# First attention: the subtraction of the second maxima, the running sum and the order of the blocks

## The chip, the cores and the metric

The kernel runs on one core of a Trainium2 chip. The time is that of one execution on the device, in microseconds (us), from runs of the same program. The core has five engines that run their own queues in order and wait for one another through semaphores: TensorE (PE, its weight loads are listed as PEld), VectorE (DVE), ScalarE (ACT), GpSimd (POOL) and SyncE (SP, which issues the transfers).

## The reference, cut to what matters

An audio tower of two layers over 16 sequences ("batches") of 255 tokens, kept as 256 rows, with 64 features. The change touches the first attention of the first layer alone: eight heads of eight features, causal, with a distance effect between two softmaxes. For each head:

```
scores = q @ k.T / sqrt(8)                      # 256 x 256, causal mask
p_     = softmax(masked scores)                 # the first softmax
distcum, disttotal = cumsum(p_), sum(p_)        # along the keys
dist   = sqrt(max((disttotal - distcum) * |i - j|, 0))
effect = clip(exp(-softplus(gamma) * dist), 1e-5, 1e5)
p      = softmax(masked scores * effect)        # the second softmax; row 0 is set to 0
out    = (p @ v) @ out_w.T + out_b
```

Before it come the tokenizer and the projections to q, k and v; after it a slice attention, a window attention and a mixture of experts, none of which the diff changes.

## The kernel before

**Blocks.** A batch has 256 queries and eight heads. They are cut into 16 blocks: block j holds queries 16j to 16j+15 of all eight heads on the 128 partitions, and along its columns the 16(j+1) keys that a causal query can see (`SPAN[j]`). All blocks of a batch lie packed in one row of 2176 columns (`PACKED`): 15, 0, 14, 1, 13, 2, 12, 3 make its first half and 11, 4, 10, 5, 9, 6, 8, 7 its second (`OFF`, `PARTS`). Products of queries and keys go to PSUM in five groups, `BANKS` (line 42), each in one of two banks in turn: a group can be computed when the group two before it has been read. `ORDER` is the order in which blocks are computed, masked and exponentiated.

**The work on one batch**, with the engine and the function:

1. `scores` (TensorE, line 709): 16 products; TensorE's rows count two records for each.
2. `masked_scores` (VectorE, 909): reads a block from PSUM, adds the causal mask, keeps it in `S` with the row's extreme in `top1`. One signal (`top_ready`) for each group.
3. `exponentials` (ScalarE, 806): 16 activations, a group as soon as it is masked; one signal, `e_ready`, after the last.
4. `running_sums` (VectorE, 918): one scan over all 2176 columns from the back, started anew at each block's last key by the table `no_reset`; then reciprocals of the sums (922 to 924). `distances` (928): a product with the table of distances.
5. `roots` (ScalarE, 816) and `effects` (821, 824): logarithm, square root and effect.
6. `scaled_scores` (VectorE, 936 to 942): effect times `S` into `Z`, in two halves, then the second maxima `top2` by a reduction and a small scan (942).
7. The shift, `Z` less the second maximum into `S2`: blocks 0 to 7 on VectorE in `shifted_scores` (952, eight operations of 16 to 128 columns, signal `s2_short`), blocks 8 to 15 on GpSimd in `shift` and `step` (881, eight operations, the first of 1152 columns, with the signals `s2_mid` and `s2_ready`).
8. `transposes` (TensorE, 721) in three thirds: the first reads the short blocks (`s2_short`), the second and third what `s2_mid` and `s2_ready` announce. `probabilities` (ScalarE, 842) takes the exponential of each third.
9. `weighted_values` (TensorE, 737), `inverse_sums` (ScalarE, 831, 833), `heads_outputs` (VectorE, 961, writes `oT`), `projection` (TensorE, 747), `added` (VectorE, 965).

**The order of the work** is written out by hand. Each engine has one step per batch that mixes stages of neighbouring batches. VectorE's step for b: `scaled_scores(b-1)`, `masked_scores(b+1)`, `shifted_scores(b-1)`, `running_sums(b+1)`, `heads_outputs(b-2)`, `distances(b+1)`, `added(b-2)`. TensorE's: first half of `weighted_values(b-2)`, scores of groups 2 to 4 of b+1, second half of the values, transposes of two thirds of b-1, `projection(b-2)`, transposes of the last third, scores of groups 0 and 1 of b+2. ScalarE's: `roots(b)`, `exponentials(b+1)`, `inverse_sums(b-2)`, first third of `probabilities(b-1)`, `effects(b)`, the other two thirds. GpSimd has the shift alone. Batches 0 and 1 and the last two are written out apart, in the blocks at the end; there the next stage's first steps and measurements stand between. Among them `ffn_prepare` clears one row of a tile (line 1241) once a transfer of zeros into it has landed, with `shifted(14)` behind it in VectorE's queue.

Two waits matter below: `scaled_scores` writes `Z` and so waits for the shift of the batch before (`s2_ready`), and GpSimd starts a batch when `top2` is there and all three thirds of the batch before are transposed.

Of the kernel before, what the change touches and what calls it, by code (L numbers as in the profile page):

```python
# [6 lines left out]
P = 128  # L7
B = 16
# [24 lines left out]
ALU = mybir.AluOpType  # L33
# [4 lines left out]
QB = P // H  # L38
NQ = ROWS // QB
SPAN = [QB * (j + 1) for j in range(NQ)]  # L40

BANKS = [[15, 14, 0], [13, 12, 4], [11, 10, 8], [9, 7, 6, 5], [3, 2, 1]]
IN_BANK = {j: sum(SPAN[k] for k in bank[:bank.index(j)]) for bank in BANKS for j in bank}
# [3 lines left out]
PACKED = PAIR * (NQ // 2)  # L47
# [57 lines left out]
def bcast(ap, shape):  # L105
    return ap.to_broadcast(shape)


def build(nc, x_chunks, weights, packed_tables, out):
    cols, _ = weight_columns()  # L110
    top = ExitStack()
    with top:
# [533 lines left out]
        def attention_stage(ctx):  # L646
# [21 lines left out]
            s_ready, top_ready = Signal("s_ready", NB), Signal("top_ready", NB)  # L668
            e_ready, log_ready, root_ready, te_ready, y_used = Signal("e_ready"), Signal("log_ready"), Signal("root_ready"), Signal("te_ready", 2), Signal("effects_used")
            s2_ready, s2_mid, s2_short, t_ready, p_ready = Signal("s2_ready"), Signal("s2_mid"), Signal("s2_short"), Signal("t_ready", 3), Signal("p_ready", 3)  # L670
# [126 lines left out]
            def scalar(act):  # L797
                a = nc.scalar

                def exponentials(b, u):  # L800
                    act.wait_ge(y_used.sem, y_used.done(b, before=2))
                    for n, bank in enumerate(BANKS):
                        act.wait_ge(top_ready.sem, top_ready.done(b, n))
                        for j in bank:
                            k = ORDER.index(j)
                            last = a.activation(  # L806
                                Ex[:, u, OFF[j]:OFF[j] + SPAN[j]], S[:, u, OFF[j]:OFF[j] + SPAN[j]], ACT.Exp,
                                bias=top1[:, u, k:k + 1], scale=-1.0)
                    last.then_inc(e_ready.sem, 1)

# [51 lines left out]
            def gpsimd(pool):  # L862
# [21 lines left out]
                def step(b, u, there):  # L884
                    pool.wait_ge(y_used.sem, y_used.done(b))
                    pool.wait_ge(t_ready.sem, t_ready.done(b, before=1))
                    wait_apart(pool)
                    shift(range(HALF, NQ), range(0, HALF + 1))
                    for first, signal in ((HALF, s2_mid), (LONG, s2_ready)):
# [7 lines left out]
            def vector(dve):  # L897
# [16 lines left out]
                def running_sums(b, u):  # L914
                    st = Steps(dve, scale_steps, 2, b)
                    dve.wait_ge(e_ready.sem, e_ready.done(b))
                    dve.wait_ge(root_ready.sem, root_ready.done(b, before=2))
                    st.link(v.tensor_tensor_scan(  # L918
                        Ex[:, u, 0:PACKED][:, ::-1], no_reset[:, ::-1], Ex[:, u, 0:PACKED][:, ::-1],
                        0.0, ALU.mult, ALU.add))  # L920

# [8 lines left out]
                def scaled_scores(b, u):  # L930
                    st = Steps(dve, shift_steps, 4, b)
                    dve.wait_ge(s2_short.sem, s2_short.done(b, before=1))
                    dve.wait_ge(s2_ready.sem, s2_ready.done(b, before=1))
# [10 lines left out]
                    st.end()  # L944

                def shifted_scores(b, u):
                    dve.wait_ge(y_used.sem, y_used.done(b))
                    dve.wait_ge(t_ready.sem, t_ready.done(b, 0, before=1))

                    def shift(j):  # L950
                        at = OFF[j] // QB
                        return v.tensor_scalar(S2[:, WIDE_OFF[j]:WIDE_OFF[j] + SPAN[j]], Z[:, OFF[j]:OFF[j] + SPAN[j]],  # L952
                                               top2[:, at:at + 1], None, ALU.subtract)

                    for j in range(HALF):
                        shift(j).then_inc(s2_short.sem, 1) if j == HALF - 1 else shift(j)

# [10 lines left out]
                def step(b, u, there):  # L968
                    if there(-1):
                        scaled_scores(b - 1, 1 - u)  # L970
                    if there(1):
                        masked_scores(b + 1, 1 - u)
                    if there(-1):
                        shifted_scores(b - 1, 1 - u)
                    if there(1):
# [30 lines left out]
                def keep_mix():  # L1006
                    dve.wait_ge(fw_tensor, 3)
                    v.tensor_copy(mix_w[0:D1].rearrange("p (k h) c -> p k (h c)", k=2),
                                  psum[0:D1, BANK_MIX:BANK_MIX + 2, 0:HP * D1]).then_inc(fw_vector, 1)
                return step, masked_scores, scaled_scores, shifted_scores, running_sums, distances, heads_outputs, added, \  # L1010
                    keep_small, keep_wide, keep_mix

            signals = [y_ready1, s_ready, top_ready, e_ready, log_ready, root_ready, te_ready, y_used, s2_ready, s2_mid,
                       s2_short, t_ready, p_ready, pv_ready, inv_ready, o_ready, y_done, h_added]
# [831 lines left out]
        with nc.Block() as block:  # L1846
# [161 lines left out]
            def _(dve):  # L2008
                st = Steps(dve, ln_steps)
                attn, masked, scaled, shifted, running_sums, distances, heads_outputs, added, \  # L2010
                    keep_small, keep_wide, keep_mix = attn_vector(dve)
# [13 lines left out]
                masked(2, 0)  # L2025
                shifted(0, 0)
                running_sums(2, 0)
# [6 lines left out]
                ffn_prepare()  # L2034
                shifted(B - 2, 0)
                heads_outputs(B - 3, 1)
# [3 lines left out]
                added(B - 3, 1)  # L2040
                shifted(B - 1, 1)
                ffn_norm(1, 1)
# [142 lines left out]
```

## Time and profile before

| | |
|---|---|
| median of 3 runs | 847.26 us (847.05 to 851.98) |
| the profiled execution | 852.05 us, with a span of 849.9 us from its first to its last instruction |
| busy in the span | TensorE 713.9 us (84%), VectorE 689.5 (81%), ScalarE 557.6 (66%), GpSimd 178.9 (21%) |
| mean granted clock of TensorE | 0.910 |
| the scan of the running sums, line 918 | 16 times, 75.1 us |
| the shift on GpSimd, line 881 | 128 operations, 62.6 us |
| steps of the first attention | from about 104 us (first mask) to about 455 us (last `added`) |

In a timeline a row gives the start and the time of consecutive instructions of one engine and line, the engine, line and operation, the tiles written and read, the shape of the first and how many there are (x8); in brackets stands the idle time of the engine ahead of it and what ended it. A busy engine at high share is not by that the bound: of an idle engine one asks what it waited for.

### The profile page before, as it was taken

The page shows a single profiled execution, that of the slowest core. Times are in us where ns is not written, and L with a number is a line of the kernel's source. Part 1 is how long each engine was busy: PE and PEld are TensorE (multiplying, and loading weights), DVE is VectorE, ACT ScalarE, POOL GpSimd, SP SyncE. Part 2 cuts the span into 40 slices and gives each one's busy share as a digit, 9 for nine tenths or more (in the row PEclk, how much of TensorE's full clock was granted, in tenths as well). Part 3 has the DMA queues.
Part 4 walks back from the last instruction along what each step waited for, and adds up shares of the span by engine and source line. Part 5 has one row for each costly group of instructions (what it writes and reads, how often), then busy time and mean ns, then how long its engine had stood idle before and what let it go on. Part 6 is the DMA issues. An engine that isn't in the chain of part 4 may idle for free.

```text
span 849.9 us, 17925 instructions
## 1 busy us (share of the span) xinstructions
PE 713.9 (84%) x5382; PEld 586.4 (69%) x5382; DVE 689.5 (81%) x2175; ACT 557.6 (66%) x1300; POOL 178.9 (21%) x243
## 2 busy tenths in 40 slices
PE   7999873787778788777778899999888989879997
PEld 5887663676677777667665677777665666568887
DVE  4777578999999999989886778888756888878884
ACT  2667456888988989988933666666645666635442
POOL 2112101111111111221213121111114555500000
PEclk8999985899988989998789999999978999969998
DMA  4405000001100000000021000000000000000001
GB/s 148 151 25 211 3 9 6 3 8 9 8 7 7 7 7 6 6 6 3 4 59 38 2 1 0 0 0 0 1 1 1 0 0 1 1 1 2 0 0 50
DMA packets 55670, 16.80 MB, mean 20 GB/s; under 512 B 51344, under 2 KB 53520, under 8 KB 54864
## 3 DMA queue, kind: packets, MB, share of 16 engines
q1 hardware_dynamic: 55632, 16.34, 8.2%
q8 instruction: 19, 0.31, 0.1%
q14 instruction: 19, 0.16, 0.1%
HBM read 6.89 MB, written 1.05 MB: 9 GB/s over the span
## 4 chain that ended last, share of the span: by engine, by line
PE 40%; DVE 25%; issue 11%; ACT 9%; POOL 2%; DVEq 1%; ACTq 0%; POOLq 0%
DVE Ex L918 8%; PE psum L709 5%; PE psum L1071 3%; ACT Ex L806 3%; PE psum L1664 3%; PE psum L1089 3%; PE psum L1138 3%; PE psum L737 3%; DVE least L939 2%; DVE S L909 2%; DVE Z L936 2%; PE psum L1389 2%; DVE Hd L1792 2%; PE psum L1104 2%; PE psum L1408 2%
## 5 line engine op out<-in xcount | busy, mean ns | idle before, releaser
L709 PE MATMUL psum<-QK,Qd 128*128 (+12 forms) x512 | 101.4, 358 | 30.0 <-DVE top L909 30.0
L709 PEld LDWEIGHTS psum<-QK,Qd 128*128 128x128 f32 x512 | 94.2, 236 | 41.6 <-DVE top L909 29.8
L881 POOL TENSOR_TENSOR S<-Z,top 128x16 f32<-128x16 f32 (+3 forms) x128 | 62.6, 526 | 273.4 <-DVE top L942 273.4
L737 PE MATMUL psum<-PT,Vm 128*128 128x128 f32 (+1 forms) x512 | 95.2, 343 | 5.5 <-ACT PT L842 3.2
L806 ACT ACTIVATE Ex<-S,top 128x256 f32<-128x256 f32 (+15 forms) x256 | 80.2, 396 | 16.4 <-DVE top L909 16.2
L737 PEld LDWEIGHTS psum<-PT,Vm 128*128 128x128 f32 x512 | 79.0, 200 | 12.3 <-issue 4.8
L816 ACT ACTIVATE Ex<-Ex,scale 128x256 f32<-128x256 f32 (+15 forms) x256 | 78.1, 398 | 11.3 <-DVE Ex L928 11.3
L909 DVE CUSTOM_DVE_ANT_0 S<-psum,causal 128x256 f32<-128x256 f32 (+15 forms) x256 | 61.5, 295 | 21.4 <-PE psum L709 18.3
L918 DVE TENSOR_TENSOR_SCAN Ex<-tables_sb,Ex 128x2176 f32<-128x2176 f32 x16 | 75.1, 4692 | 3.0 <-ACT Ex L806 2.8
L721 PE MATMUL psum<-W,S 128*128 128x128 f32 x384 | 58.0, 312 | 8.3 <-DVE S L952 8.1
L842 ACT ACTIVATE PT<-psum 128x1024 f32<-128x1024 f32 x48 | 48.4, 1017 | 17.8 <-PE psum L721 17.1
L721 PEld LDWEIGHTS psum<-W,S 128*128 128x128 f32 x384 | 52.7, 166 | 10.7 <-DVE S L952 8.6
L1229 POOL TENSOR_TENSOR Wn<-Wn,winv 128x1024 f32<-128x1024 f32 x16 | 30.4, 1902 | 131.7 <-DVE winv L1264 131.6
L747 PE MATMUL psum<-out_wb,oT 128*128 128x64 f32 x64 | 13.4, 347 | 44.3 <-DVE oT L961 44.3
L205 PE MATMUL psum<-fill_x,fill_w 128*128 128x512 bf16 x120 | 42.6, 411 | 2.0 <-DVE fill_x L271 2.0
L747 PEld LDWEIGHTS psum<-out_wb,oT 128*128 128x128 f32 x64 | 11.5, 254 | 47.4 <-issue 47.4
L1508 POOL TENSOR_TENSOR Kd<-Kw,W 128x1024 f32<-128x1024 f32 x16 | 30.5, 1906 | 58.2 <-ACT Kw L1481 45.3
L936 DVE SCALAR_TENSOR_TENSOR Z<-Ex,S 128x1088 f32<-128x1088 f32 x32 | 39.7, 1278 | 0.0
L939 DVE TENSOR_REDUCE least<-Z 128x68 f32<-128x1088 f32 x32 | 39.5, 1271 | 0.0
L928 DVE SCALAR_TENSOR_TENSOR Ex<-Ex,tables_sb 128x2176 f32<-128x2176 f32 x16 | 38.6, 2410 | 0.0
L1389 PE MATMUL psum<-Kd,Qw 128*128 128x512 f32 x64 | 35.3, 678 | 1.5 <-DVE Aw L1540 1.5
L824 ACT ACTIVATE Ex<-Ex 128x1088 f32<-128x1088 f32 x32 | 33.8, 1104 | 0.5
(276 smaller groups left out, 1723.8 us busy)
## 6 DMA issues: line engine op xcount, KB each, us to landing
tables_sb<-tables SPq DMA_DIRECT2D x1, 2176.0 KB, 8.3
chunks<-x_chunks SPq DMA_DIRECT2D x16, 128.5 KB, 2.1
Qd<-S SPq DMA_DIRECT2D x2, 1024.0 KB, 4.9
Vm<-S SPq DMA_DIRECT2D x2, 1024.0 KB, 4.6
Qd<-QK SPq DMA_DIRECT2D x128, 8.0 KB
W<-weights SPq DMA_DIRECT2D x1, 1842.0 KB, 12.5
Vm<-V SPq DMA_DIRECT2D x32, 32.0 KB, 2.3
out<-h_all SPq DMA_DIRECT2D x1, 768.0 KB, 3.6
```

The source lines that it names most:

```text
L709: last = t_.matmul(psum[:, (u * NB + n) % 2, at:at + SPAN[j]], Qd[:, u, j].rearrange("p h q -> p (h q)"), QK[:, bass.ds(b * ROWS, SPAN[j]) ...
L721: last = t_.transpose(psum[:, 2 + 2 * ((3 * u + c) % 2) + n // 4, (n % 4) * P:(n % 4 + 1) * P], S2[:, at:at + P], ident)
L737: last = t_.matmul(psum[:, 6 + u, kb * P:ROWS], vm[kb], mine, start=(h == 0 and kb == 0), stop=(h == H - 1 and kb == 0), skip_group_check= ...
L806: last = a.activation(Ex[:, u, OFF[j]:OFF[j] + SPAN[j]], S[:, u, OFF[j]:OFF[j] + SPAN[j]], ACT.Exp, bias=top1[:, u, k:k + 1], scale=-1.0)
L816: last = a.activation(at, at, ACT.Ln, scale=scale[:, u, k:k + 1])
L842: a.activation(mine, psum[:, bank:bank + 2, :], ACT.Exp, scale=-1.0).then_inc(p_ready.sem, 1)
L881: return g.tensor_tensor(shifted_to[:, mine, keys], scores_of[:, mine, keys], bcast(least_of[:, mine, None], [P, len(rows), len(columns) * ...
L909: last = v.tensor_tensor_reduce(S[:, u, OFF[j]:OFF[j] + SPAN[j]], psum[:, (u * NB + n) % 2, at:at + SPAN[j]], causal[:, 2 * P - SPAN[j]:], ...
L918: st.link(v.tensor_tensor_scan(Ex[:, u, 0:PACKED][:, ::-1], no_reset[:, ::-1], Ex[:, u, 0:PACKED][:, ::-1], 0.0, ALU.mult, ALU.add))
L936: st.step(v.scalar_tensor_tensor(Z[:, part], Y[:, u, part], 1e-5, S[:, u, part], ALU.max, ALU.mult))
L939: st.step(v.tensor_reduce(least[:, part.start // QB:part.stop // QB], Z[:, part].rearrange("p (c k) -> p c k", k=QB), X, ALU.min))
L1389: last = t_.matmul(psum[:, SCORE_BANK + t, :], Qw[:, u, t].rearrange("p n q -> p (n q)"), Kd[:, u, t].rearrange("p h k -> p (h k)"), start ...
```

## The change

- `BANKS`: the groups become [15, 14, 0], [13, 12, 3], [2, 1, 11, 10], [9, 8, 7], [4, 5, 6]. The first eight blocks in that order are the eight of the packed row's first half.
- `exponentials` gives a second signal, `e_first`, after the first eight.
- `running_sums` makes two scans of 1088 columns, the first after `e_first`, the second after `e_ready`. Its wait for `root_ready` is gone.
- `shifted_scores` is gone from VectorE, in the steps and in the parts written out at either end. GpSimd's step gets eight subtractions of 16 to 128 columns ahead of its eight, with the maximum of each row spread over the columns, and gives `s2_short`.
- `scaled_scores` waits for `s2_ready` alone.

```diff
-BANKS = [[15, 14, 0], [13, 12, 4], [11, 10, 8], [9, 7, 6, 5], [3, 2, 1]]
+BANKS = [[15, 14, 0], [13, 12, 3], [2, 1, 11, 10], [9, 8, 7], [4, 5, 6]]
...
                                 bias=top1[:, u, k:k + 1], scale=-1.0)
+                            if k == HALF - 1:
+                                last.then_inc(e_first.sem, 1)
                     last.then_inc(e_ready.sem, 1)
...
                     wait_apart(pool)
+                    for j in range(HALF):
+                        at = OFF[j] // QB
+                        last = g.tensor_tensor(S2[:, WIDE_OFF[j]:WIDE_OFF[j] + SPAN[j]], Z[:, OFF[j]:OFF[j] + SPAN[j]],
+                                               bcast(top2[:, at:at + 1], [P, SPAN[j]]), ALU.subtract)
+                    last.then_inc(s2_short.sem, 1)
                     shift(range(HALF, NQ), range(0, HALF + 1))
...
-                    st = Steps(dve, scale_steps, 2, b)
-                    dve.wait_ge(e_ready.sem, e_ready.done(b))
-                    dve.wait_ge(root_ready.sem, root_ready.done(b, before=2))
-                    st.link(v.tensor_tensor_scan(
-                        Ex[:, u, 0:PACKED][:, ::-1], no_reset[:, ::-1], Ex[:, u, 0:PACKED][:, ::-1],
-                        0.0, ALU.mult, ALU.add))
+                    st = Steps(dve, scale_steps, 3, b)
+                    for part, ready in zip(PARTS, (e_first, e_ready)):
+                        dve.wait_ge(ready.sem, ready.done(b))
+                        sums = Ex[:, u, part][:, ::-1]
+                        st.step(v.tensor_tensor_scan(sums, no_reset[:, part][:, ::-1], sums, 0.0, ALU.mult, ALU.add))
+                    st.wait()
...
-                    dve.wait_ge(s2_short.sem, s2_short.done(b, before=1))
                     dve.wait_ge(s2_ready.sem, s2_ready.done(b, before=1))
...
-                def shifted_scores(b, u):
-                    dve.wait_ge(y_used.sem, y_used.done(b))
-                    dve.wait_ge(t_ready.sem, t_ready.done(b, 0, before=1))
-
-                    def shift(j):
-                        at = OFF[j] // QB
-                        return v.tensor_scalar(S2[:, WIDE_OFF[j]:WIDE_OFF[j] + SPAN[j]], Z[:, OFF[j]:OFF[j] + SPAN[j]],
-                                               top2[:, at:at + 1], None, ALU.subtract)
-
-                    for j in range(HALF):
-                        shift(j).then_inc(s2_short.sem, 1) if j == HALF - 1 else shift(j)
-
...
-                    if there(-1):
-                        shifted_scores(b - 1, 1 - u)
                     if there(1):
                         running_sums(b + 1, 1 - u)
...
                 masked(2, 0)
-                shifted(0, 0)
                 running_sums(2, 0)
...
                 ffn_prepare()
-                shifted(B - 2, 0)
                 heads_outputs(B - 3, 1)
...
                 added(B - 3, 1)
-                shifted(B - 1, 1)
                 ffn_norm(1, 1)
```

## Rows read from the trace of the kernel before

**Rows 1.** Windows: busy us of PE, PEld, DVE, ACT, POOL; then PEclk, DMA.
```profile
240.20:253.90 13.70, 10.48 (x73) 9.49 (x71) 12.65 (x48) 12.63 (x32) 3.91 (x8) 1.00 0.08 6
253.90:260.70 6.80, 6.46 (x25) 6.09 (x25) 6.80 (x7) 5.80 (x13) 0.00 (x0) 0.50 0.08 7
```

**Rows 2.** Table of waits, 150 to 390 us: total, times, longest.
```profile
PE psum L747 <- DVE oT L961: 35.8, 11, 4.2
...
DVE S L909 <- PE psum L709: 11.3, 15, 1.4
```

**Rows 3.** Timeline of one step: start, time, engine, line, operation.
```profile
242.32 0.42 DVE L909 CUSTOM_DVE_ANT_0 S<-psum,causal 128x256 f32<-128x256 f32 x1
242.65 3.91 POOL L881 TENSOR_TENSOR S<-Z,top 128x1152 f32<-128x1152 f32 x8 [15.47 <-DVE top L942]
...
243.38 2.00 PE L709 MATMUL psum<-QK,Qd 128*128 x14
...
244.66 0.36 DVE L909 CUSTOM_DVE_ANT_0 S<-psum,causal 128x192 f32<-128x192 f32 x1 [0.72 <-PE psum L709]
...
245.55 2.93 ACT L806 ACTIVATE Ex<-S,top 128x192 f32<-128x192 f32 x10 [0.22 <-DVE top L909]
...
245.57 0.86 PE L709 MATMUL psum<-QK,Qd 128*128 x6 [0.19 <-DVE top L909]
...
247.04 1.43 DVE L952 TENSOR_SCALAR S<-Z,top 128x16 f32<-128x16 f32 x8
248.51 4.69 DVE L918 TENSOR_TENSOR_SCAN Ex<-tables_sb,Ex 128x2176 f32<-128x2176 f32 x1
...
248.96 1.91 PE L721 MATMUL psum<-W,S 128*128 128x128 f32 x16
...
253.69 0.41 DVE L961 TENSOR_TENSOR oT<-psum,oT 64x255 f32<-64x255 f32 x1
...
254.24 1.09 PE L747 MATMUL psum<-out_wb,oT 128*128 128x64 f32 x4 [3.37 <-DVE oT L961]
...
255.12 1.92 PE L721 MATMUL psum<-W,S 128*128 128x128 f32 x8
...
261.81 0.40 DVE L909 CUSTOM_DVE_ANT_0 S<-psum,causal 128x256 f32<-128x256 f32 x1
```

**Rows 4.** GpSimd's operations by shape, 140 to 441 us: busy us, mean ns.
```profile
L881 POOL TENSOR_TENSOR S<-Z,top 128x1152 f32<-128x1152 f32 x16 | 34.1, 2130 | 273.4 <-DVE top L942 273.4
L881 POOL TENSOR_TENSOR S<-Z,top 128x16 f32<-128x16 f32 x64 | 13.9, 217 | 0.0
```

**Rows 5.** The two scans by line: ns at least, median, at most.
```profile
L918 DVE TENSOR_TENSOR_SCAN Ex<-tables_sb,Ex x16: 4686/4692/4694, 111.6 to 406.1; 128x2176 f32<-128x2176 f32 x16
...
L942 DVE TENSOR_TENSOR_SCAN top<-restart,least x16: 441/441/443, 141.4 to 435.7; 128x136 f32<-128x136 f32 x16
```

**Rows 6.** A VectorE product in a later stage: line 380, and its timeline.
```profile
L380 DVE TENSOR_TENSOR win_xn<-win_xn,rstd x12: 291/292/1895, 619.3 to 697.2; 128x128 f32<-128x128 f32 x12
...
624.04 1.91 POOL L1508 TENSOR_TENSOR Kd<-Kw,W 128x1024 f32<-128x1024 f32 x1 [12.93 <-DVE A L1285]
...
624.20 1.90 DVE L380 TENSOR_TENSOR win_xn<-win_xn,rstd 128x128 f32<-128x128 f32 x1
```

**Rows 7.** Timeline, the scans of batches 0 and 1.
```profile
111.62 4.69 DVE L918 TENSOR_TENSOR_SCAN Ex<-tables_sb,Ex 128x2176 f32<-128x2176 f32 x1 [1.42 <-ACT Ex L806]
...
128.96 4.69 DVE L918 TENSOR_TENSOR_SCAN Ex<-tables_sb,Ex 128x2176 f32<-128x2176 f32 x1 [0.49 <-ACT Ex L806]
```

**Rows 8.** Timeline of the last two batches, 428 to 485 us.
```profile
427.88 0.48 DVE L1241 MEMSET ffn_xT<- 1x512 f32 x1 [5.67 <-DMA ffn_xT<-W]
...
429.88 3.67 PE L721 MATMUL psum<-W,S 128*128 128x128 f32 x16 [6.02 <-DVE S L952]
...
436.23 3.81 DVE L952 TENSOR_SCALAR S<-Z,top 128x16 f32<-128x16 f32 x8
...
447.53 5.41 PE L737 MATMUL psum<-PT,Vm 128*128 128x256 f32 x32
```

More of the change, by code:

```diff
@@ L668, in attention_stage @@
             s_ready, top_ready = Signal("s_ready", NB), Signal("top_ready", NB)
-            e_ready, log_ready, root_ready, te_ready, y_used = Signal("e_ready"), Signal("log_ready"), Signal("root_ready"), Signal("te_ready", 2), Signal("effects_used")
+            e_first, e_ready, log_ready, root_ready, te_ready, y_used = Signal("e_first"), Signal("e_ready"), Signal("log_ready"), Signal("root_ready"), Signal("te_ready", 2), Signal("effects_used")
             s2_ready, s2_mid, s2_short, t_ready, p_ready = Signal("s2_ready"), Signal("s2_mid"), Signal("s2_short"), Signal("t_ready", 3), Signal("p_ready", 3)
@@ L1009, in keep_mix @@
                                   psum[0:D1, BANK_MIX:BANK_MIX + 2, 0:HP * D1]).then_inc(fw_vector, 1)
-                return step, masked_scores, scaled_scores, shifted_scores, running_sums, distances, heads_outputs, added, \
+                return step, masked_scores, scaled_scores, running_sums, distances, heads_outputs, added, \
                     keep_small, keep_wide, keep_mix
-            signals = [y_ready1, s_ready, top_ready, e_ready, log_ready, root_ready, te_ready, y_used, s2_ready, s2_mid,
+            signals = [y_ready1, s_ready, top_ready, e_first, e_ready, log_ready, root_ready, te_ready, y_used, s2_ready, s2_mid,
                        s2_short, t_ready, p_ready, pv_ready, inv_ready, o_ready, y_done, h_added]
@@ L2009, in _ @@
                 st = Steps(dve, ln_steps)
-                attn, masked, scaled, shifted, running_sums, distances, heads_outputs, added, \
+                attn, masked, scaled, running_sums, distances, heads_outputs, added, \
                     keep_small, keep_wide, keep_mix = attn_vector(dve)
```

## The prediction

> **What bounds the kernel now.** The change lies in the first attention, so I read the windows over two of its steps first. Between 240.20 and 253.90 us VectorE is busy for 12.65 of 13.70 us and ScalarE for 12.63, GpSimd for 3.91; between 253.90 and 260.70 VectorE is busy throughout, and TensorE runs at 0.50 of its clock [rows 1]. A busy share does not say which wait ends last, so the table of waits comes next: from 150 to 390 us TensorE waits 35.8 us for `oT` of VectorE before the projection, and VectorE waits 11.3 us for TensorE's scores [rows 2]. Each waits for the other, so the step is a ring through both. The timeline of one step shows it [rows 3]: VectorE masks from 242.32, waits 0.72 us for bank 2, starts that at 244.66, does the eight short subtractions from 247.04 (1.43 us), the scan from 248.51 (4.69 us) and `oT` at 253.69; TensorE has waited 3.37 us for it, projects at 254.24, transposes the last third at 255.12, goes on to scores and values, and gives the next bank 2. The next mask starts at 261.81: the step is 19.49 us. The eight subtractions and the scan lie in the ring. GpSimd starts at 242.65 and is done 3.91 us later; TensorE asks for the first two thirds at 248.96 and for the last at 255.12.
>
> **The change, part by part.** All times below are from the first mask op (242.32 is 0).
>
> *Subtractions off VectorE.* Eight of them, 1.43 us per step, leave the stretch between the last mask (they start at 4.72) and the scan (6.19) [rows 3]. They free time only if the scan can start earlier. Before, it cannot: ScalarE's last ten exponentials start at 245.55 and take 2.93 us, to 248.48, so a whole scan would start at 248.5 with or without the subtractions [rows 3].
>
> *Scan in halves, new order of banks.* The first half needs eight exponentials, now the first eight: the last two of them are the first of bank 2 (blocks of 48 and 32). ScalarE does ten in 2.93 us, 0.29 each, so they are done some 0.7 us after bank 2 is masked (about 4.1); VectorE still has six blocks to mask then. The second half needs all sixteen, at about 6.2 as before, and is asked for only after the first half. So the scan starts when the masks end. Its price: a scan of 136 columns takes 441 ns, one of 2176 takes 4692 [rows 5], so 2.08 ns a column and 0.16 fixed; two halves cost at most 0.16 more, at least nothing, as instructions overlap at their ends; I take 0.1. The banks: 2 and 3 hold seven products before and after, 2.00 us together [rows 3], but bank 2 has four of them instead of three. By count it comes 0.29 us later, by columns (448 for 512) 0.12 earlier; VectorE waits there, so this is on the ring. The three products of the last bank, 144 columns together, take 0.86 us [rows 3], as much apiece as the seven wider ones: the count is the nearer measure, so I take 0.2 later. Together a step gains 1.43 - 0.1 - 0.2 = 1.13 us, if nothing else stands in the way. Neither edit issues or moves a DMA; the waits dropped (`root_ready`, `s2_short`) follow from others that stay.
>
> *Subtractions onto GpSimd.* They go ahead of its eight wide ones, so what is queued behind is `s2_mid` and `s2_ready`. Its wait for all three thirds of the batch before was there already. GpSimd takes 217 ns for 16 columns and 2130 for 1152 [rows 4]: 1.68 ns a column and 0.19 fixed. Eight with 576 columns in all are 1.52 + 0.97 = 2.49 us; the eight there now, of 16, 16, 16, 16, 64, 64, 256 and 1152 columns, would by this take 4.2 and take 3.91 as they overlap, so 2.16 remain. GpSimd then runs 0.33 to 2.49 on the short ones, to 4.57 on the 1152, to 5.17 on three small ones (`s2_mid`), to 5.75 on the 256 and to 6.40 on the last three (`s2_ready`). TensorE asks for the first two thirds from 6.6 on and for the last at 12.8: covered, if GpSimd keeps to this. If it doesn't, TensorE waits, and VectorE before it may write `Z` again. The Trainium skill, GPSIMD Engine Reference, section Performance versus the Vector engine, gives 2.6 cycles an element at 1.2 GHz for such an operation; by that estimate the 576 columns take 1.25 us, the step is 0.28 us longer and my time 843. The rows are this shape and this chip, so the sum goes by them.
>
> *The two engines side by side.* Here is the cost that decides. A VectorE product of two SBUF tensors (line 380) that takes 0.29 us took 1.90 when GpSimd was in a 1.91 us operation: it ended 0.15 us after that one [rows 6]. Eight subtractions of this very line took 3.81 us instead of 1.43 beside GpSimd's [rows 8]. The masks, which read one operand from PSUM, go on while GpSimd runs (242.65 to 246.56) and wait for TensorE alone [rows 2, 3]. No row has a scan beside a GpSimd operation. It could cost nothing (a conflict only delays, so no less), or wait like that product; it reads both operands from SBUF, so the nearest row is the 1.90, and I take the wait. The Trainium skill, SBUF — State Buffer, section SBUF: two separate sides, says that VectorE and GpSimd share a port pair, held for a whole instruction, and counts a VectorE operation with two SBUF inputs among the holders. By that rule the price below falls due; the trace agrees for the product, and has no scan to show.
>
> With masks ending at about 4.9, GpSimd is in its three small operations. The first half waits up to 0.25 for one to end (0.15 taken) and runs to 7.5; one held-up operation slips in between the halves (0.2 for 16 columns to 0.6 for 256; 0.2 taken); the second half ends at 10.1. The 256 and one small one pass beside the reciprocals and `oT`; then the distances, again two SBUF tensors, hold up the last two (0.25 + 0.2), so the scaling, which may not overwrite `Z` before `s2_ready`, waits 0.45. That is 0.8 us per step, between 0 (no conflict) and 2.7 (the scan meets the 1152, 2.1, and the 256, 0.6). Net gain 1.13 - 0.8 = 0.33. There are fourteen steps in which a subtraction stood ahead of a scan (batches 0 to 13 ahead of 2 to 15): 14 x 0.33 = 4.6 us.
>
> *Head.* The scans of batches 0 and 1 wait 1.42 and 0.49 us for the last exponential with GpSimd idle [rows 7]; in halves these go, less 0.1 each: 1.7 us (0 to 1.9). The work behind follows on them.
>
> *Tail.* Batch 14's subtractions stand behind a 5.67 us wait of VectorE for a transfer (427.88), and TensorE waits 6.02 us for them [rows 8]. GpSimd will have done them by then. What ends the stage is batch 15: VectorE has its maxima 1.43 us sooner, at 434.8; GpSimd starts at about 435.0, and 6.1 us later, at 441.1, all is shifted. The last third, behind the exponential of the first, is transposed by about 443. Before, the 3.81 us of subtractions began at 436.23, and the values of batch 15 started at 447.53 [rows 8]; with two exponentials and one logit product between, they now start near 445.5. 2.0 us, between 0 and the 3.8 of that row.
>
> *The clock.* TensorE's granted clock is 0.50, its lower level (1.2 GHz), for 6.8 us from the projection on, after the wait of 3.37 us [rows 1, 3]. A shorter wait may spare it. The bank 2 wait is 0.72 us here and 1.4 at its longest [rows 2, 3]; the difference over half of the steps is 5 us either way, in the range, not in the sum.
>
> **Sum.** 4.6 + 1.7 + 2.0 = 8.3 us. The profiled execution took 852.05 us (span 849.9): 843.75. The median of the runs is 847.26, 4.79 below it, so I predict **839.0 us**.
>
> **Rivals.** *The scan does not conflict.* For it: masks and reductions don't, and no row shows a scan that does. Against: both its operands are in SBUF. 14 x 1.13 + 3.7 = 19.5 us: 832.5, as a median 828. *GpSimd becomes the bound, slower.* Place: its queue between the maxima and `s2_mid`. If the short subtractions take longer than 2.16 us, the first half of the scan runs into the 1152 instead of behind it, `s2_mid` falls behind the scan, and each 0.1 us is 0.1 us per step. The gain is gone from 2.75 us on (8.3 / 14 = 0.59 more); at 0.5 us each (one of 256 columns comes to 0.62) they take 3.67: 14 x 1.51 - 8.3 = 12.8 us slower, 860. Against: the 16-wide row has 0.217. *The halves don't start early.* If ScalarE gets to bank 2 late, the first half waits as the whole scan does: no gain in steps or head, 14 x 0.1 paid, tail gained: 847. Against: ScalarE waits before bank 2 now, and the first half has over 0.5 us of slack.
>
> **How the numbers follow.** Forecast 0.6, no conflict 0.2, GpSimd the bound 0.1, no early start 0.1. The forecast's own range is 833 to 845 (net gain 0 to 0.7 per step, and 1 us of head and tail). The range is 824 to 850: it takes in the first rival, the last, and the lower part of GpSimd's. A measurement tells 1% (8.5 us) from nothing; 838.8 splits the forecast in two. Faster: 0.3 + 0.2 = 0.5; same: 0.3 + 0.1 + 0.01 = 0.41; slower: 0.09.
>
> **What would show it.** The scan as two rows per step of about 2.4 us, the first starting with the masks' end and not after ScalarE. If I am right, some of these rows are longer than 2.4 by a wait for GpSimd, and GpSimd's run of sixteen stretches past 6.1 us to around 13; the step is 19.1 to 19.2. Halves of 2.4 throughout and a step near 18.3 show the first rival. A VectorE wait for GpSimd ahead of the scaling of over 1 us, or TensorE waiting for GpSimd ahead of the transposes, shows the second. In the tail TensorE's wait of 6 us should be gone. Wrong I am above all if the 0.8 us is.

## The result, and the profile after

The changed kernel takes 840.33 us (median of 12 runs, 835.65 to 844.29), the kernel before 847.94 in the same comparison (12 runs): a ratio of 0.990, 95% interval 0.9878 to 0.9922. It is faster by 7.6 us; 839.0 was forecast.

The profiled pair shows more. The execution after took 837.32 us (span 835.5), that of before 852.05 (849.9): 14.4 us between the spans. By four marks in the two traces: up to the first mask 0.9 us more; from there to batch 0's second maxima 1.6 less; to the start of batch 14's scaling 7.7 less; to batch 15's heads' outputs 3.3 less; behind that, where nothing was changed, 2.6 less. This last stretch lies between 390.3 and 396.1 us over the thirteen profiled runs of this document, the longest being that of before, so a single pair is no measure of a change of 1%; the medians are. The profiled execution of before lies 4.1 us above its median, that of after 3.0 below.

Two groups of the page of after:

```profile
L926 DVE TENSOR_TENSOR_SCAN Ex<-tables_sb,Ex 128x1088 f32<-128x1088 f32 x32 | 80.4, 2554 | 0.0
...
L883 POOL TENSOR_TENSOR S<-Z,top 128x16 f32<-128x16 f32 (+3 forms) x128 | 105.6, 860 | 0.0
```

The scans together take 80.4 us where the whole ones took 75.1, and GpSimd's wide shift, the same 128 operations, 105.6 us where it took 62.6. Two halves back to back take 4.74 us where neither is held up (rows under "Head" below), sixteen pairs 75.8; the other 4.6 us of the scans, and the 43 us more of GpSimd, are waits for each other. GpSimd by shape from 150 to 390 us (line, form, count; busy us, mean ns):

```profile
L883 POOL TENSOR_TENSOR S<-Z,top 128x16 f32<-128x16 f32 x48 | 44.8, 934 | 0.0
L883 POOL TENSOR_TENSOR S<-Z,top 128x1152 f32<-128x1152 f32 x12 | 25.5, 2125 | 0.0
L883 POOL TENSOR_TENSOR S<-Z,top 128x64 f32<-128x64 f32 x24 | 13.4, 559 | 0.0
L883 POOL TENSOR_TENSOR S<-Z,top 128x256 f32<-128x256 f32 x12 | 7.4, 618 | 0.0
```

The 1152 takes what it took [rows 4], and the 256 has its mean of 620 ns of before. Of the small ones, those of 16 columns have a mean of 934 ns where it was 217 [rows 4]: some of them are held for a whole scan.

A steady step in the timeline (start, time, engine, line, operation; in brackets the idle time ahead and what ended it):

```profile
259.06 0.40 DVE L916 CUSTOM_DVE_ANT_0 S<-psum,causal 128x256 f32<-128x256 f32 x1
259.42 2.16 POOL L892 TENSOR_TENSOR S<-Z,top 128x16 f32<-128x16 f32 x8 [14.26 <-DVE top L948]
261.48 0.21 DVE L916 CUSTOM_DVE_ANT_0 S<-psum,causal 128x48 f32<-128x48 f32 x1 [0.83 <-PE psum L709]
261.53 8.24 POOL L883 TENSOR_TENSOR S<-Z,top 128x1152 f32<-128x1152 f32 x8
263.51 0.24 DVE L916 CUSTOM_DVE_ANT_0 S<-psum,causal 128x80 f32<-128x80 f32 x1 [0.48 <-PE psum L709]
264.05 5.29 DVE L926 TENSOR_TENSOR_SCAN Ex<-tables_sb,Ex 128x1088 f32<-128x1088 f32 x2
269.83 0.41 DVE L955 TENSOR_TENSOR oT<-psum,oT 64x255 f32<-64x255 f32 x1
270.16 2.41 DVE L935 SCALAR_TENSOR_TENSOR Ex<-Ex,tables_sb 128x2176 f32<-128x2176 f32 x1
272.49 0.27 DVE L959 TENSOR_TENSOR h_all<-h_all,psum 128x128 f32 x1
272.69 1.28 DVE L942 SCALAR_TENSOR_TENSOR Z<-Ex,S 128x1088 f32<-128x1088 f32 x1
```

Counted from the first mask (259.06): the masks end and the scan starts at 5.0 (6.2 before); the halves end at 10.3 (10.9); the distances start at 11.1 (11.7); the scaling at 13.6, with no wait for GpSimd, which was done at 10.7. The next first mask comes at 277.96: 18.90 us, where it was 19.49 [rows 3]. The halves are 2.42 and 2.95 us.

### The profile page after: what moved, and what is told of

The parts are those of the page before. It is cut to its first block, busy times and chain, and to the rows that moved or that the text cites. A ratio compares the mean times of both kernels' runs of the same rounds, so it can differ in the third digit from the quotient of the medians.

```text
span 835.5 us, 17912 instructions
## 1 busy us (share of the span) xinstructions
PE 707.8 (85%) x5372; PEld 579.5 (69%) x5382; DVE 667.5 (80%) x2063; ACT 556.8 (67%) x1300; POOL 255.8 (31%) x371
## 3 DMA queue, kind: packets, MB, share of 16 engines
HBM read 6.89 MB, written 1.05 MB: 10 GB/s over the span
## 4 chain that ended last, share of the span: by engine, by line
PE 40%; DVE 27%; issue 14%; ACT 4%; POOL 2%; DVEq 1%; ACTq 0%; POOLq 0%
DVE Ex L926 8%; PE psum L709 7%; PE psum L1063 3%; PE psum L1081 3%; PE psum L1656 3%; PE psum L1130 3%; DVE least L945 3%; DVE S L916 3%; DVE Z L942 2%; DVE Hd L1784 2%; PE psum L737 2%; PE psum L1096 2%; DVE Ex L935 2%; PE psum L1381 2%; PE psum L1073 2%
## 5 line engine op out<-in xcount | busy, mean ns | idle before, releaser
L709 PE MATMUL psum<-QK,Qd 128*128 (+12 forms) x512 | 105.0, 367 | 34.1 <-DVE top L916 34.1
L709 PEld LDWEIGHTS psum<-QK,Qd 128*128 128x128 f32 x512 | 96.2, 239 | 46.0 <-DVE top L916 30.3
L883 POOL TENSOR_TENSOR S<-Z,top 128x16 f32<-128x16 f32 (+3 forms) x128 | 105.6, 860 | 0.0
L892 POOL TENSOR_TENSOR S<-Z,top 128x16 f32<-128x16 f32 (+7 forms) x128 | 34.6, 307 | 187.6 <-DVE top L948 187.6
L926 DVE TENSOR_TENSOR_SCAN Ex<-tables_sb,Ex 128x1088 f32<-128x1088 f32 x32 | 80.4, 2554 | 0.0
L721 PE MATMUL psum<-W,S 128*128 128x128 f32 x384 | 53.0, 292 | 2.2 <-ACT PT L844 1.2
L721 PEld LDWEIGHTS psum<-W,S 128*128 128x128 f32 x384 | 48.2, 155 | 4.4 <-issue 1.7
L205 PE MATMUL psum<-fill_x,fill_w 128*128 128x512 bf16 x110 | 39.9, 421 | 2.1 <-DVE fill_x L271 2.0
L942 DVE SCALAR_TENSOR_TENSOR Z<-Ex,S 128x1088 f32<-128x1088 f32 x32 | 39.7, 1277 | 0.0
L1381 PE MATMUL psum<-Kd,Qw 128*128 128x512 f32 x64 | 33.5, 647 | 1.5 <-DVE Aw L1532 1.5
```

What stands on the lines that cost most here:

```text
L709: last = t_.matmul(psum[:, (u * NB + n) % 2, at:at + SPAN[j]], Qd[:, u, j].rearrange("p h q -> p (h q)"), QK[:, bass.ds(b * ROWS, SPAN[j]) ...
L721: last = t_.transpose(psum[:, 2 + 2 * ((3 * u + c) % 2) + n // 4, (n % 4) * P:(n % 4 + 1) * P], S2[:, at:at + P], ident)
L883: return g.tensor_tensor(shifted_to[:, mine, keys], scores_of[:, mine, keys], bcast(least_of[:, mine, None], [P, len(rows), len(columns) * ...
L926: st.step(v.tensor_tensor_scan(sums, no_reset[:, part][:, ::-1], sums, 0.0, ALU.mult, ALU.add))
L942: st.step(v.scalar_tensor_tensor(Z[:, part], Y[:, u, part], 1e-5, S[:, u, part], ALU.max, ALU.mult))
L1381: last = t_.matmul(psum[:, SCORE_BANK + t, :], Qw[:, u, t].rearrange("p n q -> p (n q)"), Kd[:, u, t].rearrange("p h k -> p (h k)"), start ...
```

## The experiments

For each kernel a mean step was worked out from its profiled run: first mask of batch 3 to that of batch 14, divided by eleven. It is 19.64 us before and 19.22 after. Eight of the eleven steps of after take 18.90 to 18.98 us, called steady below, and three take 19.49 to 20.26.

**Theory.** The early scan brings the gain; scan and GpSimd keep each other out, operation by operation, and that costs the part of it that is lost. Rivals: each edit gains for itself; the lost part comes from the scores (banks and clock) and not from GpSimd.

### Each edit alone

**Subtractions moved, one whole scan, old groups:**

```diff
-BANKS = [[15, 14, 0], [13, 12, 3], [2, 1, 11, 10], [9, 8, 7], [4, 5, 6]]
+BANKS = [[15, 14, 0], [13, 12, 4], [11, 10, 8], [9, 7, 6, 5], [3, 2, 1]]
...
-                    for part, ready in zip(PARTS, (e_first, e_ready)):
-                        dve.wait_ge(ready.sem, ready.done(b))
...
+                    dve.wait_ge(e_ready.sem, e_ready.done(b))
+                    st.link(v.tensor_tensor_scan(
+                        Ex[:, u, 0:PACKED][:, ::-1], no_reset[:, ::-1], Ex[:, u, 0:PACKED][:, ::-1],
+                        0.0, ALU.mult, ALU.add))
```

> The eight short subtractions on GpSimd as in the change, but one whole scan and the old order of banks. Theory (the ring, and a scan that may only start with the last exponential): the scan starts 6.1 to 6.4 us after the first mask, as before (6.07 to 6.19), takes 4.69 us or up to 0.3 more where GpSimd is still in its last operations, and holds up what GpSimd has left; the step stays at 19.4 to 19.7 us, the head gains nothing, the tail about 3 us: 0.995 to 1.002 of the kernel before. Rival (taking 1.43 us of work off the busiest engine is itself the gain): a step near 18.0 and 0.973.

Measured: 846.89 us, ratio 0.9997 (0.9967 to 1.0027); mean step 19.65. VectorE is free sooner and waits for ScalarE:

```profile
266.75 4.69 DVE L924 TENSOR_TENSOR_SCAN Ex<-tables_sb,Ex 128x2176 f32<-128x2176 f32 x1 [1.42 <-ACT Ex L806]
```

The 1.42 us are the 1.43 of the subtractions [rows 3], handed over to a wait, as the prediction had it for a whole scan.

**Halves and new groups, subtractions left on VectorE** (the diff's other part undone: `shifted_scores` back in its places):

> Two scans and the new order of banks, with the eight short subtractions left on VectorE between the masks and the scan, as before. Theory: the masks end at about 5.0 us, the subtractions at 6.4 to 6.5, so the first scan starts 0.3 later than the whole one did; two scans cost about 0.1 more; GpSimd is done by 4.3 and there is no conflict, each scan takes 2.40 to 2.42. Step 19.7 to 19.9, head 1.6 us better, tail the same: 1.000 to 1.005 of the kernel before. Rival (halves alone let the scan start earlier and carry the gain): a step under 19.0 and 0.985.

Measured: 851.69, ratio 1.0043 (1.0015 to 1.0072); mean step 20.13. All 32 scans take 2.40 to 2.43 us, since GpSimd is done by then.

**The changed kernel with the first half waiting for all sixteen exponentials:**

```diff
-                    for part, ready in zip(PARTS, (e_first, e_ready)):
+                    for part, ready in zip(PARTS, (e_ready, e_ready)):
```

> The changed kernel, but the first scan waits for all sixteen exponentials as the second does. Theory: the first scan starts at about 6.3 us after the first mask instead of 5.0, GpSimd is done by then (6.4) but for a small operation, each scan takes 2.40 to 2.5; the step is 19.6 to 19.9 instead of 18.9; the head gains nothing, the tail keeps its 3 us: 0.998 to 1.003 of the kernel before. Rival (the gain is the work taken off VectorE and the tail, not the early start): within 2 us of the changed kernel, 0.99.

Measured: 850.69, ratio 1.0034 (1.0003 to 1.0065); mean step 20.00.

```profile
307.61 3.91 POOL L883 TENSOR_TENSOR S<-Z,top 128x1152 f32<-128x1152 f32 x8
...
311.41 4.74 DVE L926 TENSOR_TENSOR_SCAN Ex<-tables_sb,Ex 128x1088 f32<-128x1088 f32 x2 [1.22 <-ACT Ex L806]
```

GpSimd ends at 311.5, the scan starts as it ends, and neither is held up; but the 1.22 us of wait are the gain. Against the changed kernel this one signal makes 1.0034 less 0.990 of 847 us, some 11 us. The tail kept its gain here (36.4 us between its two marks, as in after, for 39.7 before), so the early start is what the steps gain by.

**The new groups alone** (line 42 of the kernel before changed, nothing else):

> The kernel before, with the changed order of blocks alone: one whole scan, the short subtractions on VectorE. Theory (four products in the third group make VectorE wait some 0.3 us longer a step, and nothing is gained): masks end 5.0 to 5.2 us after the first one, against 4.72 to 4.76 before; step 19.7 to 19.8 us for 19.4 to 19.5; ratio 1.003 to 1.007. Rival (the order of blocks costs nothing, the halves do): ratio 0.998 to 1.002.

Measured: 853.36, ratio 1.0062 (1.0038 to 1.0087), mean step 19.88; steady steps of 19.70 to 19.76, where they were 19.40 to 19.52. The table of waits, 150 to 390 us (total, times, longest), has

```profile
DVE S L909 <- PE psum L709: 17.8, 24, 1.4
```

for 11.3 in 15 waits before [rows 2]. The masks end 5.14 to 5.20 us after the first one in steady steps, and ended at 4.73 to 4.80. So the groups cost 0.3 us a step, some 4 us in all (the ratio makes it 5.3, with an interval from 3.2 to 7.4), and are paid so that the first half can start early. No edit gains alone.

### What GpSimd and the scan take from each other

**The changed kernel without the eight short subtractions**, so that the second softmax of the short blocks runs on zeros:

```diff
-                    for j in range(HALF):
-                        at = OFF[j] // QB
-                        last = g.tensor_tensor(S2[:, WIDE_OFF[j]:WIDE_OFF[j] + SPAN[j]], Z[:, OFF[j]:OFF[j] + SPAN[j]],
-                                               bcast(top2[:, at:at + 1], [P, SPAN[j]]), ALU.subtract)
-                    last.then_inc(s2_short.sem, 1)
-                    shift(range(HALF, NQ), range(0, HALF + 1))
+                    shift(range(HALF, NQ), range(0, HALF + 1)).then_inc(s2_short.sem, 1)
```

> The changed kernel with the eight short subtractions left out altogether, so that GpSimd's run is 3.9 us as before and the short blocks' second softmax is computed from zeros. Theory (the conflict of the scan with GpSimd's operations costs some 0.5 us per step): GpSimd is done at 4.3 us after the first mask, the first scan starts at 5.0 and both take 2.40 to 2.42 with nothing between; the step is 18.3 to 18.5 instead of 18.9, the total 0.980 to 0.984 of the kernel before. Rival (the 2.95 us that one scan of a step takes in the changed kernel is the scan's own): 2.95 stays, and the time is that of the changed kernel, 0.99.

Measured: 834.06, ratio 0.9834 (0.979 to 0.9879); mean step 18.63, steady 18.34 to 18.46.

```profile
257.00 3.91 POOL L883 TENSOR_TENSOR S<-Z,top 128x1152 f32<-128x1152 f32 x8 [14.56 <-DVE top L943]
261.63 4.74 DVE L921 TENSOR_TENSOR_SCAN Ex<-tables_sb,Ex 128x1088 f32<-128x1088 f32 x2
```

GpSimd is done 0.7 us before the scan, and both halves are at 2.4. In the steady step 18.90 becomes 18.34: the two engines cost each other 0.56 us, all of it the longer half (2.95 for 2.40).

**The 256-column operation in four of 64:**

```diff
-                            shift(range(first, NQ), range(HALF + 1, LONG + 1))
+                            for row in range(first, NQ):
+                                shift(range(row, row + 1), range(HALF + 1, LONG + 1))
```

> The changed kernel, with GpSimd's operation of 256 columns issued as four of 64, row by row. Theory (VectorE's scan and GpSimd's operation keep each other out for a whole operation, and the two engines take turns): what slips in ahead of or between the halves is then an operation of 64 columns, about 0.3 us, and no longer one of 256, 0.55 us. The held-up scan falls from 2.95 to about 2.65 us and the steady step from 18.9 to about 18.65; ratio to the kernel before about 0.985, the changed kernel's being 0.991. More operations of GpSimd are held up for a scan each, so GpSimd is done later, at 10.7 to 13 us after the first mask, and if its last signal falls behind the distances the scaling waits: 0.990 to 0.995. Rival (the held-up scan is set by something else than the operation that slips in, such as the wait for the exponentials): scans stay at 2.95, ratio 0.990 to 0.992.

Measured: 841.6, ratio 0.9915 (0.9881 to 0.9949). The scans do what the theory said, 2.62 and 2.44 us where they meet GpSimd:

```profile
262.01 6.51 POOL L883 TENSOR_TENSOR S<-Z,top 128x1152 f32<-128x1152 f32 x11
265.83 4.98 DVE L927 TENSOR_TENSOR_SCAN Ex<-tables_sb,Ex 128x1088 f32<-128x1088 f32 x2
```

So the length of the operation that slips in sets the wait. But the time did not follow: steps of 18.81 us alternate with steps of 19.2 to 20.6, and the mean is 19.33. A shorter scan alone is not a shorter step, which leads to the scores.

### The scores: groups and clock

**Three products in the third group:**

```diff
-BANKS = [[15, 14, 0], [13, 12, 3], [2, 1, 11, 10], [9, 8, 7], [4, 5, 6]]
+BANKS = [[15, 14, 0], [13, 12, 3], [2, 1, 11], [10, 9, 8], [7, 6, 5, 4]]
```

> The changed kernel, with the blocks 15, 14, 0 / 13, 12, 3 / 2, 1, 11 / 10, 9, 8 / 7, 6, 5, 4 in the five groups, so that the third group has three products, as before the change, and no longer four. Theory (VectorE waits for bank 2, and a product more there costs about 0.3 us): its wait for the third group falls by about 0.3 us, and the fourth group is asked for as much sooner, so part of it comes back as a wait for that. The masks end 0 to 0.3 us sooner than the 5.06 us of the changed kernel. Since the scan then meets GpSimd's three small operations or the end of the wide one, half of that is lost again: ratio 0.985 to 0.992. Rival (the count of products in the third group costs nothing, the later masks come from something else): ratio 0.990 to 0.993 and masks that end at 5.06 us.

Measured: 835.78 (six runs, from 831.26 to 845.72), ratio 0.9864 (0.9816 to 0.9912); mean step 19.00. Three of the eleven steps take 18.64 or 18.65 us, one of them from 294.56:

```profile
296.67 0.21 DVE L916 CUSTOM_DVE_ANT_0 S<-psum,causal 128x48 f32<-128x48 f32 x1 [0.53 <-PE psum L709]
...
297.02 10.75 POOL L883 TENSOR_TENSOR S<-Z,top 128x1152 f32<-128x1152 f32 x8
297.49 0.34 DVE L916 CUSTOM_DVE_ANT_0 S<-psum,causal 128x176 f32<-128x176 f32 x1 [0.21 <-PE psum L709]
...
298.64 0.29 DVE L916 CUSTOM_DVE_ANT_0 S<-psum,causal 128x128 f32<-128x128 f32 x1 [0.33 <-PE psum L709]
...
299.39 4.79 DVE L926 TENSOR_TENSOR_SCAN Ex<-tables_sb,Ex 128x1088 f32<-128x1088 f32 x2
```

The waits of this step are 0.53, 0.21 and 0.33, where they were 0.83 and 0.48. The masks end at 4.9, the scan gets in ahead of the 256, runs its halves (2.47 and 2.39) nearly unhindered, and GpSimd waits instead, to 13.2 us after the first mask. The theory held: the fourth product cost 0.3 us, and part of it comes back as waits for the fourth group.

**Both edits at once:**

> Both edits of this call together: GpSimd's operation of 256 columns as four of 64, and the groups 15, 14, 0 / 13, 12, 3 / 2, 1, 11 / 10, 9, 8 / 7, 6, 5, 4. If each works for its own reason, the step is about 18.5 us and the ratio 0.980 to 0.985. If both only move the masks and scans against the same GpSimd operations, it is no better than the better of the two.

Measured: 842.14, ratio 0.9931 (0.9901 to 0.996), mean step 19.28. The gains do not add up, and the pair does not beat the groups alone; five of its eleven steps take 19.2 to 20.4 us. What makes just these long stays open.

**What the long steps are.** In after, TensorE in the step from 238.81 to 259.06 (20.25 us):

```profile
239.82 5.17 PE L709 MATMUL psum<-QK,Qd 128*128 x20 [2.20 <-DVE top L916]
```

and over the same time the windows (busy us of PE, PEld, DVE, ACT, POOL; then PEclk, DMA):

```profile
239.00:243.00 4.00, 3.18 (x12) 3.19 (x13) 1.96 (x19) 2.44 (x8) 3.85 (x9) 0.60 0.00 0
243.00:247.00 4.00, 4.00 (x19) 3.77 (x18) 2.90 (x17) 3.16 (x10) 2.16 (x8) 0.55 0.00 0
```

The scores of groups 2 to 4, which VectorE's masks wait for, run at the lower clock behind a pause of 2.20 us. In the steady step that starts at 259.06 they are two rows of 2.08 and 0.92 us, and the low stretch of some 3 us lies behind the pause of 2.68 us ahead of the projection, where nobody waits for TensorE. The steady step from 219.91 has the same pause, no low stretch, and the same length (one row of TensorE, then the windows of the two steps):

```profile
231.23 0.63 PE L747 MATMUL psum<-out_wb,oT 128*128 128x64 f32 x4 [2.68 <-DVE oT L955]
...
219.91:238.81 18.90, 13.97 (x94) 12.32 (x92) 17.48 (x47) 17.95 (x43) 10.36 (x16) 1.00 0.09 7
...
259.06:277.96 18.90, 15.17 (x93) 13.76 (x92) 17.48 (x46) 18.42 (x46) 10.35 (x16) 0.91 0.09 7
```

So a low stretch at that place costs nothing, and the pause does not always bring one. To test whether the pause ahead of the projection is the cause of the long steps, TensorE was given work in it: sixteen transposes of a constant, into the bank that the last third overwrites.

```diff
                         transposes(b - 1, 1 - u, (0, 1))
+                    if there(-1):
+                        pe.wait_ge(p_ready.sem, p_ready.event(b - 1, 2, before=2))
+                        for n in range(16):
+                            t_.transpose(psum[:, 2 + 2 * ((3 * (1 - u) + 2) % 2) + n // 4 % 2, (n % 4) * P:(n % 4 + 1) * P], ident, ident)
                     if there(-2):
                         projection(b - 2, u)
```

*In the changed kernel:* 

> The changed kernel, with sixteen transposes of a constant ahead of each step's projection, in TensorE's pause of 2.7 us there. Their result goes into the bank that the last third overwrites and is read by nobody. By the rows of the changed kernel eight transposes take 0.95 us, so sixteen end some 0.5 us before the heads' outputs are there and delay nothing at the full clock. Theory (the granted clock falls to 0.5 behind that pause, and steps in which the low stretch falls on the scores are 19.5 to 20.3 us long, not 18.9): the clock stays at 1.00 through the steps, all of them take 18.9 to 19.0, the mean of steps 3 to 13 falls from 19.22 to about 18.95, 3.8 us over 14 steps: ratio 0.985 to 0.988. Rival (the low clock does not follow from the pause, or a step's length does not hang on it): mean clock of the steps stays near 0.89 and the ratio is 0.989 to 0.995; at the low clock the sixteen take 1.9 us more than the pause has room for, and the ratio can go above 0.995.

*With three products in the third group:* 

> The same sixteen transposes in the kernel with three products in the third group (15, 14, 0 / 13, 12, 3 / 2, 1, 11 / 10, 9, 8 / 7, 6, 5, 4), which measured 0.9864. Theory (the clock sets the long steps): its mean step falls from 19.00 to 18.6 to 18.85, ratio 0.979 to 0.984. Rival (the clock does not hang on the pause): 0.985 to 0.992.

*In the kernel before:* 

> The kernel before, with the same sixteen transposes ahead of each projection, where its pause is 3.4 us. Theory (the prediction's remark that a shorter wait may spare the low clock, put at up to 5 us either way): the low stretch behind the pause goes; the mean step falls from 19.64 towards 19.4, ratio 0.995 to 0.998. Rival (the ring through VectorE hides TensorE's clock altogether in this kernel): 0.999 to 1.003.

Measured: 836.38, ratio 0.9863 (0.983 to 0.9895); 833.3, 0.9834 (0.9801 to 0.9867); and 858.74, **1.0123** (1.0086 to 1.016). TensorE's mean clock from 160 to 400 us rises from 0.89 to 0.94 in the changed kernel and in that of before alike, but the mean step of the first is 19.25 (19.22 without the transposes), of the second 19.03 (19.00), and that of before 20.45 for 19.64. Windows of the last:

```profile
255.50:261.70 6.20, 6.14 (x40) 5.53 (x40) 6.20 (x6) 6.20 (x15) 0.00 (x0) 1.00 0.09 8
261.70:264.00 2.30, 0.03 (x1) 0.03 (x1) 2.27 (x9) 1.40 (x6) 0.55 (x1) 1.00 0.00 0
264.00:268.20 4.20, 4.20 (x21) 4.20 (x21) 2.01 (x17) 3.12 (x9) 3.36 (x8) 0.59 0.00 0
```

The projection and all behind it now run at full clock, so TensorE is done sooner and pauses 2.3 us ahead of the scores instead; here the clock falls behind that pause, and the scores are the work that VectorE waits for. Seven of the eleven steps of this kernel are like this one (20.89 to 21.11 us). The other four have the same pause ahead of the scores, 2.30 to 2.45 us, but no low stretch behind it, and take 19.39 to 19.60, as in the kernel before; one of them, beside the long one:

```profile
243.60:263.09 19.49, 15.46 (x108) 13.97 (x108) 18.44 (x53) 17.45 (x40) 3.91 (x8) 1.00 0.09 7
263.09:283.98 20.89, 16.88 (x108) 15.55 (x108) 18.39 (x54) 17.67 (x40) 3.91 (x8) 0.92 0.08 6
```

So the transposes themselves cost nothing, and the low clock on the scores costs some 1.4 us a step. My theory fell: a step's length hangs on which work the low stretch covers, not on the mean clock. Which of several like pauses brings a low stretch, these runs do not show. Of the gain that two of these kernels have in the median (0.4% and 0.3%, with intervals that overlap those of the kernels without), nothing lies in the steps.

The lowest median is that of the changed kernel with three products in the third group and the transposes: 0.9834, its interval below that of the change (0.9878 to 0.9922), but not told apart from the same groups without the transposes (0.9816 to 0.9912).

## Why the prediction was right, and where it was not

- **Why the time falls: right.** The scan starts with the masks' end in halves, 1.2 us sooner; alone the edits give 0.9997 and 1.0043, and without the early start 1.0034.
- **Short subtractions on GpSimd: right.** 2.15 to 2.16 us, where 2.16 came from the rows. The estimate of 2.44 (0.28 more) that follows from the Trainium skill, GPSIMD Engine Reference, section Performance versus the Vector engine, is above what the trace shows. The second rival needed 2.75.
- **The engines side by side: the mechanism right, its size too large.** A scan and a GpSimd operation exclude each other, and the first rival falls. The step forecast 0.8 us: 0.15 at the first half, 0.2 between, 0.45 ahead of the scaling. In the step shown the first was 0, the second 0.55 (it was the 256 that slipped in) and the third 0; in others the 0.55 stands ahead of the first half and none between. The third price did not fall due, as GpSimd was done at 10.7, beside the reciprocals, and the distances start at 11.1. Over the whole run the scans lost 4.6 us to GpSimd, where fourteen times 0.8 is 11.2: the long steps, whose scans start later, lost nothing. The Trainium skill, SBUF — State Buffer, section SBUF: two separate sides, by which a VectorE operation with two SBUF inputs holds the shared ports for a whole instruction, agrees with the scan's rows, 2.95 us for 2.40.
- **The new groups: too small.** 0.2 was forecast and 0.3 is measured, alone and in the change. In long steps more is lost there: VectorE waits 21.1 us for scores from 150 to 390 us, where it waited 11.3 [rows 2], and 17.8 with the new groups alone.

```profile
PE psum L747 <- DVE oT L955: 28.8, 12, 2.7
DVE S L916 <- PE psum L709: 21.1, 27, 2.0
```

  Of the ring's two waits the one for `oT` fell from 35.8 us [rows 2] to 28.8, and the other rose by 9.8.

- **Net per step.** Forecast 0.33, step 19.1 to 19.2. The steady step gained 0.5 to 0.6, the mean 0.42 (19.22). The steady gain adds up: 1.2 at the scan's start less 0.55 and 0.05 for two scans.
- **The clock: not spared.** It was left out of the sum, as something a shorter wait might spare. The wait ahead of the projection is 2.68 us instead of 3.37 in the steps shown, but TensorE's mean clock from 160 to 400 us is 0.89 before and after; the low stretch (0.5, 1.2 of 2.4 GHz) falls on the scores in some steps instead. These take back 0.29 us a step (19.22 less the steady mean of 18.93), where the kernel before lost 0.18 (19.64 less 19.46).
- **Head: right.** 1.6 us for 1.7; the two rows of scans have no wait ahead, where 1.42 and 0.49 us stood [rows 7].

```profile
111.04 4.74 DVE L926 TENSOR_TENSOR_SCAN Ex<-tables_sb,Ex 128x1088 f32<-128x1088 f32 x2
...
128.20 4.74 DVE L926 TENSOR_TENSOR_SCAN Ex<-tables_sb,Ex 128x1088 f32<-128x1088 f32 x2
```

- **Tail: too small.** 3.3 us for 2.0, still inside its bounds. TensorE's wait of 6.02 us [rows 8] is one of 0.97:

```profile
413.43 3.91 POOL L883 TENSOR_TENSOR S<-Z,top 128x1152 f32<-128x1152 f32 x8
...
416.21 1.09 PE L721 MATMUL psum<-W,S 128*128 128x128 f32 x8 [0.97 <-POOL S L883]
...
418.40 0.48 DVE L1233 MEMSET ffn_xT<- 1x512 f32 x1 [4.88 <-DMA ffn_xT<-W]
```

  Of the 1.43 us forecast between the memset and batch 15's maxima, 1.34 came. Another 1.05 is that the memset's transfer landed sooner, counted from batch 14's scaling (12.70 us behind it, 13.75 before), which I took as fixed; the rest, 0.95, lies behind batch 15's maxima, where I had 0.6.
- **The rivals.** The scan does conflict; no wait for GpSimd stands ahead of the scaling; and the halves start early, with no idle time ahead of any of the 32 (0.0 in the page's row). The last rival was priced too low: `late_first` is that kernel, and took 850.69 where 847 was put down, a price that left out the groups' 0.2 a step.
- **The sum.** 8.3 forecast, 7.6 between the medians. In the profiled pair head, steps and tail make 12.7 us. Which of them is smaller in an average run, the profiles cannot tell; that stays open. That the total came so close is in part luck: the conflict was priced too high and the tail's gain too low, while the groups were priced too low and the loss in the long steps was not in the sum; these errors offset one another.

## What to carry to other kernels

Moving work to an idle engine gained here only because the freed engine had its next input earlier too: an extra signal after half of the exponentials made the difference between 1.003 and 0.990. Before two engines are set side by side, look at what each runs at that moment and how long its single operations are, since the wait is one operation of the other. And before a pause of TensorE is filled, look at where the next pause will stand and who waits for the work behind it: filling the harmless one moved the low clock onto the scores and made the kernel before 1.2% slower, and left the steps of the changed kernel as they were.

## What the hardware did that was not expected

A GpSimd operation of 16 columns that meets a scan takes as long as the scan: 2.33 to 2.43 us beside a half. With the subtractions moved and the scan left whole, one such operation takes 4.60 to 4.67 us in four of the sixteen batches. Between two such waits one GpSimd operation got in: of 0.6 us between the halves or, where it was split, of 0.3. The engines took turns. The mask operations, with one input in PSUM, were not held up: the longest takes 0.43 us beside GpSimd's sixteen operations, as before.

TensorE's low stretches moved with the pause: in the kernel before, with the pause ahead of the projection filled, the stretch at 0.59 lies behind a pause of 2.3 us ahead of the scores, and the kernel is 1.2% slower at a higher mean clock (0.94 for 0.89). Not every pause brought one: pauses of 2.30 to 2.45 us there, and of 2.68 in the changed kernel, were also followed by the full clock. No single edit of the change moved the time by as much.
